# Leaf networks taken half by half, their routing for the first half inside the third sweep, the hand-over between their units, and the leaf mask summed in PSUM

## Reference, cut to the part around the change

The whole is a decoder of four layers on x (1024 tokens x 128) with a context of 6404 rows. Each layer adds a gated attention over the context and a gated feedforward. The change lies in layer 0, between its attention over the context and its feedforward, which is three leaf networks (q, k, v) and a softmax attention on their outputs. Each network sends a token down a tree of 15 nodes to one of 16 leaves, and each leaf has a two-layer net of width 64.

## Time and profile before

| | us |
|---|---|
| time, median of 3 runs | 3127.88 (3120.01 to 3132.72) |
| the profiled execution, its own time | 3128.37 |
| its span in the profile | 3126.4 |
| TensorE busy | 3009.3 (96%) |
| ScalarE busy | 2522.6 (81%) |
| VectorE busy | 494.3 (16%) |
| GpSimd busy | 205.8 (7%) |

### The profile page before, as it was taken

How to read it: one execution, slowest core, us unless ns; L and a number is a source line. 1 busy time by engine, 2 the same in 40 slices (tenths; PEclk the granted TensorE clock), 3 DMA queues, 4 the chain that set the end, 5 groups by cost and what they waited for, 6 DMA issues and landing times.

```text
span 3126.4 us, 54830 instructions
## 1 busy us (share of the span) xinstructions
PE 3009.3 (96%) x18636; PEld 1138.3 (36%) x18636; DVE 494.3 (16%) x1341; ACT 2522.6 (81%) x2892; POOL 205.8 (7%) x732
## 2 busy tenths in 40 slices
PE   5899999999989799999999999899899999999999
PEld 3333333323333523333333334666522222322256
DVE  2310010000122501100111013644300000100012
ACT  2699999999933299999999997322399999999963
POOL 3000000000000000000000001100000000000000
PEclk9899999999989999999999999999899999999999
DMA  6222121111240012112211124010011111111110
GB/s 161 65 63 74 47 68 52 37 37 57 62 105 0 14 53 64 60 58 73 66 37 39 53 66 124 21 46 1 3 37 37 37 37 46 54 38 36 37 39 8
DMA packets 166931, 157.25 MB, mean 50 GB/s; under 512 B 20776, under 2 KB 121628, under 8 KB 166748
## 3 DMA queue, kind: packets, MB, share of 16 engines
q1 hardware_dynamic: 159776, 149.27, 16.0%
q0 software_dynamic: 1088, 3.34, 0.3%
q10 hardware_dynamic: 5884, 2.08, 0.3%
HBM read 121.89 MB, written 32.91 MB: 50 GB/s over the span
## 4 chain that ended last, share of the span: by engine, by line
PE 92%; DVE 4%; issue 1%; SPq 1%; ACT 1%; POOL 1%; DMA 0%; ACTq 0%; DVEq 0%; POOLq 0%
PE PS L2243 40%; PE PS L2262 31%; PE PS L754 5%; PE PS L739 5%; PE PS L741 2%; PE PS L1050 2%; PE PS L1036 1%; PE PS L1513 1%; PE PS L1510 1%; SPq L1591 1%; PE PS L1037 0%; PE PS L1085 0%; PE PS L2223 0%; PE PS L2156 0%; PE PS L2229 0%
## 5 line engine op out<-in xcount | busy, mean ns | idle before, releaser
L2018 ACT ACTIVATE probs<-PS 128x1024 f32<-128x1024 f32 x2496 | 2283.2, 1234 | 41.7 <-PE PS L2262 36.7
L2243 PE MATMUL PS<-probs,vr 128*32 128x512 f32 (+1 forms) x9984 | 1327.4, 604 | 1.9 <-DVE accs L2488 1.9
L2262 PE MATMUL PS<-qs,kr 35*128 35x512 f32 (+2 forms) x4992 | 1067.2, 482 | 8.8 <-ACT probs L2018 3.4
L2262 PEld LDWEIGHTS PS<-qs,kr 35*128 35x128 f32 x4992 | 449.1, 184 | 1187.3 <-ACT probs L2018 819.1
L1849 POOL COPY vr<-vs 128x72 f32 (+1 forms) x624 | 157.8, 253 | 2694.6 <-PE PS L2243 2473.8
L777 ACT ACTIVATE probs<-PS 128x512 f32<-128x512 f32 x192 | 114.5, 598 | 272.0 <-PE PS L739 143.9
L2243 PEld LDWEIGHTS PS<-probs,vr 128*32 128x32 f32 x9984 | 197.3, 108 | 339.5 <-issue 272.2
L754 PEld LDWEIGHTS PS<-wide,probs 128*128 128x128 f32 x1280 | 151.5, 194 | 17.5 <-issue 16.7
L754 PE MATMUL PS<-wide,probs 128*128 128x128 f32 x1280 | 153.8, 277 | 0.5 <-DVE kf L812 0.5
L2488 DVE COPY accs<-PS 128x512 f32<-128x512 f32 x12 | 8.3, 692 | 782.8 <-PE PS L2229 782.8
L739 PE MATMUL PS<-xT,wide 128*128 128x512 f32 x224 | 106.7, 594 | 1.0 <-DVE probs L796 1.0
(11 more groups left out here) (313 smaller groups left out, 1203.2 us busy)
## 6 DMA issues: line engine op xcount, KB each, us to landing
kr<-key_pieces SPq DMA_DIRECT2D x1248, 64.0 KB
key_pieces<-kparts SPq DMA_DIRECT2D x172, 96.0 KB, 2.8
kr<-mask_strips SPq DMA_DIRECT2D x624, 4.0 KB
values<-kf SPq DMA_DIRECT2D x34, 216.0 KB, 4.1
vs<-values SPq DMA_DIRECT2D x2, 3672.0 KB, 16.9
c_T<-turned_context SPq DMA_DIRECT2D x18, 192.0 KB, 4.1
key_pieces<-probs SPq DMA_DIRECT2D x32, 96.0 KB, 3.2
c_in<-turned_context SPq DMA_DIRECT2D x16, 192.0 KB, 4.2
```

What stands on the lines that cost most here:

```text
L2018: sc.activation(prob[n % RING][:, :, q0:], PS[:, bank:bank + 2, q0:], ACT.Exp, scale=SCALE).then_inc(p_ready, 1)
L2243: last = te.matmul(PS[32 * j:32 * j + 32, 7, q0:], vr[s.buf(c)][:, at_v:at_v + 32], prob[(n + j // 2) % RING][:, j % 2, q0:], start=fresh, ...
L2262: last = te.matmul(o, kr[b][own, p, :], qs[own, T8 // 2 * s.hh + p, 512 * s.qh + q0:512 * s.qh + 512], start=True, stop=True)
```

```diff
-EARLY_AT = (0, 2, 5)
+EARLY_AT = (0, 3, 6)
...
-        fw1 = [wide32[:, S * n:S * n + S] for n in range(3)]
-        fw2 = [wide32[:, S * (3 + n):S * (4 + n)] for n in range(3)]
+        slots = wide32.rearrange("p (i h f) -> p i h f", i=T8, h=2)
+        FW_AT = (((0, 0), (2, 0)), ((4, 0), (0, 1)), ((2, 1), (4, 1)))
...
-        used = 4096
+        used = 0
 
         def scratch(shape):
 
             nonlocal used
             n = shape[0] * shape[1]
             used += n
-            return probs_flat[:, used - n:used].rearrange("p (a b) -> p a b", b=shape[1])
-
-        bits = scratch([NT * 3, NODES])
-        paths = [None] + [scratch([NT * 3, 2 ** l]) for l in range(1, DEPTH)]
-        leaf = scratch([NT * 3, 32])
-        leaf_T = wide32[0:96, 6 * S:7 * S]
-        leaf_Tb = wide32[0:96, 7 * S:7 * S + S // 2].bitcast(BF16)
+            return h_T[:, used - n:used].rearrange("p (a b) -> p a b", b=shape[1])
+
+        bits = scratch([NH * 3, NODES])
+        paths = [None] + [scratch([NH * 3, 2 ** l]) for l in range(1, DEPTH)]
+        leaf = scratch([NH * 3, 32])
+        leaf_T = [slots[0:96, 6, h, :] for h in range(2)]
+        leaf_Tb = [slots[0:96, 7, h, 0:256].bitcast(BF16) for h in range(2)]
+
+        def fw_chunk(net, layer, c):
+
+            i, where = FW_AT[net][layer]
+            return slots[:, i + c // 4, where, P * (c % 4):P * (c % 4) + P]
         hid = [probs_flat[:, 512 * r:512 * r + 512] for r in range(4)]
         qkv = [accs[:, n, :] for n in range(3)]
...
         def between_sp(sp, a, load_values):
             if a == 0:
-                for n, net in enumerate(NETS):
-                    sp.dma_start(fw1[n].rearrange("p (l h) -> p l h", l=LEAVES), t[f"L0_ffn_{net}_w1"].rearrange("l d h -> d l h")).then_inc(fw_in[n], 16)
-                    sp.dma_start(fw2[n].rearrange("p (c o) -> p c o", c=HC),
-                                 t[f"L0_ffn_{net}_w2"].rearrange("(c l) h o -> (l h) c o", c=HC)).then_inc(fw_in[n], 16)
+                for n, layer in ((1, 1), (2, 0), (2, 1)):
+                    for k in range(2):
+                        leaf_nets(sp, n, layer, k)
                 load_values()
             if a == 1:
                 for i in range(9):
@@ -641,6 +644,17 @@
             if a == 2:
                 for i in range(E3):
                     gelu_experts(sp, 1, i)
+
+        def leaf_nets(sp, n, layer, k):
+
+            i, where = FW_AT[n][layer]
+            dst = slots[:, i + k, where, :]
+            if layer == 0:
+                src = t[f"L0_ffn_{NETS[n]}_w1"].rearrange("l d h -> d l h")[:, LEAVES // 2 * k:LEAVES // 2 * (k + 1), :]
+                sp.dma_start(dst.rearrange("p (l h) -> p l h", h=64), src).then_inc(fw_in[n], 16)
+            else:
+                src = t[f"L0_ffn_{NETS[n]}_w2"].rearrange("(c l) h o -> (l h) c o", c=HC)[:, HC // 2 * k:HC // 2 * (k + 1), :]
+                sp.dma_start(dst.rearrange("p (c o) -> p c o", o=D), src).then_inc(fw_in[n], 16)
...
             v = nc.vector
-
-            v.memset(leaf[:, :, :], 0.0)
-            dve.wait_ge(f_node, 1)
-            ps = PS[:, 2, 0:NT * 3 * NODES].rearrange("p (n m) -> p n m", n=NT)
-            b3 = bits[:, :, :].rearrange("p (n m) k -> p n (m k)", n=NT)
...
+
+        def seam0_dve(dve, chain):
+
+            v = nc.vector
+            heads_dve(dve, chain, 0, 1, 0, 6)
+            heads_dve(dve, chain, 0, 1, 1, 7)
+            project_dve(dve, chain, 0, 1, 7)
+            ln_dve(chain, 1, 1)
+            leaf_dve(dve, chain, 1, 2)
+            leaf_turn_dve(dve, 1, 7).then_inc(f_leafT, 1)
+            dve.wait_ge(gram_ps, 1)
+            v.scalar_tensor_tensor(gram_v[:, :], b5[:, 4, :], gram[:, D:D + 1], PS[:, 3, 0:D], ALU.mult, ALU.add).then_inc(gram_sb, 1)
             dve.wait_ge(gram_ps, 2)
-            v.tensor_tensor(kv_sum[:, :], PS[:, 6, 0:D], kv_mask[:, :], ALU.mult).then_inc(gram_sb, 1)
-            for u in range(3 * 2 * HC):
-                dve.wait_ge(f_relu, u + 1)
-                v.tensor_tensor(hid[u % 4], hid[u % 4], PS[:, 2 + u % 2, :], ALU.mult).then_inc(f_masked, 1)
-
+            v.tensor_tensor(kv_sum[:, :], PS[:, 2, 0:D], kv_mask[:, :], ALU.mult).then_inc(gram_sb, 1)
+
+        def fff_dve(dve, chain):
+            v = nc.vector
...
+        def seam0_act(act, u):
+
...
+            if u == 3:
+                turn_act(act, 0, 6)
+            if u == 7:
+                ln_act(act, 1, 1, 6)
+
         def fff_act(act):
             sc = nc.scalar
-            act.wait_ge(f_leafT_ps, 1)
-            ps = PS[0:96, 4:6, :].rearrange("p b n -> p (b n)")
-            sc.activation(leaf_T, ps, ACT.Copy)
-            sc.activation(leaf_Tb, ps, ACT.Copy).then_inc(f_leafT, 1)
-            for u in range(3 * 2 * HC):
-                net, k = divmod(u, 2 * HC)
+            act.wait_ge(pv_done, SWEEPS[3].quads + 2 * SWEEPS[3].n)
+            for u in range(2 * 3 * HC):
+                h, net, c = u // (3 * HC), u // HC % 3, u % HC
                 act.wait_ge(f_up, u + 1)
                 if u >= 4:
                     act.wait_ge(f_out, u - 3)
-                col = B1_AT + HC * net + k // 2
+                col = B1_AT + HC * net + c
                 sc.activation(hid[u % 4], PS[:, u % 2, :], ACT.Relu, bias=cols_w[:, col:col + 1]).then_inc(f_relu, 1)
-                if k == 2 * HC - 1:
-                    act.wait_ge(f_net_ps, net + 1)
-                    b = 4 + 2 * (net % 2)
-                    sc.activation(qkv[net], PS[:, b:b + 2, :].rearrange("p b n -> p (b n)"), ACT.Copy).then_inc(f_net, 1)
+                if c == HC - 1:
+                    act.wait_ge(f_net_ps, u // HC + 1)
+                    sc.activation(qkv[net][:, cols(h)], PS[:, 4 + u // HC % 2, :], ACT.Copy).then_inc(f_net, 1)
+                seam0_act(act, u)
...
+        def nodes_pe(pe, h, bank):
+
+            for j in range(NH):
+                n = NH * h + j
+                last = nc.tensor.matmul(PS[:, bank, j * 3 * NODES:(j + 1) * 3 * NODES], xT[:, n * P:(n + 1) * P], cols_w[:, 0:3 * NODES], start=True, stop=True)
+            last.then_inc(f_node, 1)
+
+        def leaf_turn_pe(pe, h, bank):
+
+            pe.wait_ge(f_leaf, h + 1)
+            for j in range(NH):
+                last = nc.tensor.transpose(PS[0:96, bank, j * P:j * P + P], leaf[:, 3 * j:3 * j + 3, :].rearrange("p m l -> p (m l)"), ident[:, :])
+            last.then_inc(f_leafT_ps, 1)
+
+        def seam0_pe(pe, u):
+
+            te = nc.tensor
+            if u == 1:
+                heads_pe(pe, 0, 1, 0, 6)
+                heads_pe(pe, 0, 1, 1, 7)
+                te.matmul(PS[:, 3, 0:D], gram[:, 0:D], wv5[:, 4, :], start=True, stop=True).then_inc(gram_ps, 1)
+            if u == 3:
+                turn_pe(pe, 0, 1, 6)
+            if u == 4:
+                project_pe(pe, 0, 1, 7)
+            if u == 7:
+                ln_pe(pe, 1, 1, 6)
+            if u == 8:
+                pe.wait_ge(ln_xT, LN_COPIED[1, 1])
+                nodes_pe(pe, 1, 2)
+            if u == 11:
+                leaf_turn_pe(pe, 1, 7)
+            if u == 16:
+                pe.wait_ge(gram_sb, 2)
+                te.matmul(PS[:, 2, 0:D], wv5[:, 3, :], gram_v[:, :], start=True, stop=False)
+                te.matmul(PS[:, 2, 0:D], sum_bk[:, :], wv5[:, 4, :], start=False, stop=False)
+                te.matmul(PS[:, 2, 0:D], b5[0:1, 3, :], n_bv[0:1, :], start=False, stop=True).then_inc(gram_ps, 1)
+
         def fff_pe(pe):
             te = nc.tensor
-            pe.wait_ge(early_ev, EARLY_AT[0] + 2)
-            pe.wait_ge(ln_xT, LN_COPIED[1, 1])
-            for n in range(NT):
-                last = te.matmul(PS[:, 2, n * 3 * NODES:(n + 1) * 3 * NODES], xT[:, n * P:(n + 1) * P], cols_w[:, 0:3 * NODES], start=True, stop=True)
-            last.then_inc(f_node, 1)
-            pe.wait_ge(gram_sb, 2)
-            te.matmul(PS[:, 6, 0:D], wv5[:, 3, :], gram_v[:, :], start=True, stop=False)
-            te.matmul(PS[:, 6, 0:D], sum_bk[:, :], wv5[:, 4, :], start=False, stop=False)
-            te.matmul(PS[:, 6, 0:D], b5[0:1, 3, :], n_bv[0:1, :], start=False, stop=True).then_inc(gram_ps, 1)
-            pe.wait_ge(f_leaf, 1)
-            for n in range(NT):
-                last = te.transpose(PS[0:96, 4 + n // 4, n % 4 * P:n % 4 * P + P], leaf[:, 3 * n:3 * n + 3, :].rearrange("p m l -> p (m l)"), ident[:, :])
-            last.then_inc(f_leafT_ps, 1)
-            pe.wait_ge(f_leafT, 1)
-            n_units = 3 * 2 * HC
+            n_units = 2 * 3 * HC
 
             def up(u):
-                net, k = divmod(u, 2 * HC)
-                c, half = divmod(k, 2)
-                cols = slice(512 * half, 512 * half + 512)
-                if k == 0:
-                    pe.wait_ge(fw_in[net], 32)
+                h, net, c = u // (3 * HC), u // HC % 3, u % HC
+                if u % (3 * HC) == 0:
+                    if h:
+                        pe.wait_ge(f_leafT, 1)
+                    else:
```

(84 more changed lines are left out.)

## The result

The kernel after the change took 3103.67 us (median of 5 runs, 3098.40 to 3106.83) against 3123.49 us before (median of 5, 3120.01 to 3132.72). The ratio is 0.993, with a 95% interval of 0.9919 to 0.9942, so it is faster by 18 to 25 us. The profiled execution took 3106.83 us, with a span of 3105.2 us.

The account below looks back on a forecast made before the run. It took a serial hand-over of 24.7 us to bound the kernel there, then TensorE the units; 16.2, 3.3, 4 us and a halved copy, less 1 and 1.5, were put at 21, less 2 for disturbance: 3109 us, range 3102 to 3120.

Parts of the forecast that it names:

- half the last copy: At the end of the networks' units, the last accumulator copy of 1.03 us is halved.
- the turn of the second half: Between units, the turn for the second half's nodes queues on ScalarE behind a network's copy, costing 1.5 us.
- The exchange of the stretch for its work: Between fourth sweep and first unit, 24.7 us of hand-over give way to 8.5 us of TensorE work, saving 16.2 us.
- The clock in the first units: In the first 15 us of units, the clock stays up instead of 0.78, giving back 3.3 us.
- The mask in PSUM gives nothing by itself in a unit: In the leaf networks' units, bound by TensorE at 2.27 us each, moving the mask into PSUM as such gains nothing.
- The net boundaries: At two inner net boundaries TensorE waits some 2.5 us each; six shorter waits cost about 1 us together, saving 4 us.
- The start of the pipeline: At the start of the leaf networks' units, starting the pipeline costs some 1 us.
- The disturbance of the third sweep: In the sweep, extra matmuls and weight loads cost 2 us, besides about 1.5 us of TensorE work in the third sweep.
- The forecast's case for the other side: In the third sweep, weight and unrolled key loads delay keys half a microsecond in some forty chunks; time near 3145 us.

## Why the prediction was right in its main step and low in its size

The forecast was 3109 us, 18.9 us less than the first measurement of before. Measured were 3103.67 us against 3123.49, 19.8 us less, faster by over 0.5% as forecast, and inside the range of 3102 to 3120 us. The change's own effect in the traces is 22.2 us, 3 us more than forecast. The mechanism was right, and the step that failed is the pricing of the smaller terms, three of which were mis-sized: the third sweep was charged 3.5 us (1.5 us of work and 2 us of disturbance) and got 0.5 us longer; the waits at the net boundaries, where one network ends and the next begins, were to give back 4 us and gave 2.1; the start of the pipeline was charged 1 us and cost nothing that shows. The first and the last made the forecast too small and the middle one too large, so part of its closeness (18.9 us forecast, 19.8 us by the medians) is luck.

There is a slip in the sum too. The forecast's terms are 16.2 us for the hand-over less its work, 3.3 for the clock, 4 for the boundaries and 0.5 for half the last copy, less 1 for the start and 1.5 for the turn of the second half: 21.5 us, not 21, from which it took 2 us of disturbance. With the measured sizes they are 17.2 + 3.0 + 2.1 + 0.4 - 1.2 = 21.5 us with no disturbance to take off, and 0.7 of the 22.2 us belongs to no term.

**Main cause, shown.** The gain is the hand-over of the second half, which ran in front of the leaf networks' units as a serial chain of 24.7 us and now runs between them. With that hand-over alone put back in front of the units, the kernel took 3121.50 us against 3103.67, and the stage from the sweep's last accumulator copy to the first turn of v took 137.6 us against 121.5 with the change and 144.3 before: 16.1 of the stage's 22.7 us. The other 6.6 us stayed gained with that order put back, 3.8 of them because the chain then routes one half of the tokens only.

**The exchange of the stretch for its work: right.** The forecast put 24.7 us against 8.5 us of TensorE work, 7 us of that between units. Of the stage after the change, the 48 units take 2.23 us each and the six bias products 0.87, 112.2 us together. The stage's 121.5 us leave 9.3 us: 1.2 us for the turn of the second half (1.5 forecast), 0.5 us of waits for ReLUs, 0.7 us for the last copy, and by difference 7 us of hand-over work. Another 0.5 us is the lengthening of the third sweep, so 24.7 us were exchanged for 7.5, a gain of 17.2 us.

**The clock in the first units: right.** The forecast gave 3.3 us, from a granted clock of 0.78 over 15 us. With TensorE's waits in the old hand-over filled by matmuls on constants, the units took 115.5 us from the first one to the last copy, against 118.5: 3.0 us. After the change the granted clock is 1.00 through the first 26 us, where it was 0.67. The Trainium skill, "TensorE: Matmul & The Clock Gate", section "What's actually happening", says that the throttled level is the default and that activity releases it; the trace agrees: the clock was at 0.50 of full, so 1.2 GHz, from 884.7 us, when TensorE had been waiting, until 908.6 us, 6.9 us into dense units. The clock as a whole is worth at least 4.4 of the 22.7 us, measured with nearly all of the waits filled, and an estimated 6.2 us, since the added matmuls delayed that run by an estimated 1.8 us.

**The mask in PSUM gives nothing by itself in a unit: right.** With only the mask moved into PSUM in the kernel before, the stage took 142.8 us against 144.3, and units still followed each other every 2.28 us: TensorE sets their pace, and the multiplication was hidden beneath the next unit's pair of matmuls. The 1.4 us are the multiplications at the two boundaries between networks.

**The net boundaries: a gain that was oversized.** The forecast read 2.5 us lost at each of two boundaries, from two neighbouring lines of the chain of waits, and a saving of 4 us. The chain follows what released an instruction, and TensorE's own timeline shows it at work on the next unit's pair for 1.2 of these 2.5 us; idle were 1.33 us each. So 2.66 us became 0.5 (three waits of 0.18 us), a saving of 2.1 us.

**The start of the pipeline: a cost that didn't come.** The forecast charged 1 us. The first unit's pair of matmuls starts at 873.11 us, right where the sweep's last product ends, and the second unit's pair covers the first ReLU.

**The disturbance of the third sweep: a cost that didn't come.** The forecast laid 1.5 us of extra TensorE work in it and took off 2 us more for its matmuls and weight loads. It went from 186.61 to 187.11 us, 0.5 us in all; with the first half's nodes and leaf choice taken out again it took 186.57 us with the weight loads still there. So six loads of 256 KB and the written-out key loads cost nothing that shows, and the 1.7 us of matmuls (busy 1.1 us for the nodes, 0.6 us for the turn) are hidden but for 0.5 us; that they lie in the sweep's waits for exponentials was not tried by itself. The forecast's case for the other side, keys delayed by these loads and a time near 3145 us, is gone with this; nor does it add up, since half a microsecond in each of forty chunks is 20 us, and 20 us more on a forecast gain of 21 us ends near 3127 us.

**What the forecast didn't see.** The place of the first half's nodes and leaf choice is worth more than their length. Run behind the sweep, ahead of the first unit, they hold it back by 6.1 us, and the clock falls in that time and costs 3.4 us in the first units (7.0 us for what takes 3.6 us): 9.5 us, the stage at 131.1 us. This and the 16.1 us of the second half's hand-over can't be added, as the low clock in the first units is in both.

**The rest of the difference.** The two profiled spans differ by 21.2 us, made up of 22.7 us for the stage, 0.5 us back in the third sweep, 4.4 us that the execution after was ahead at the end of the second sweep, and 5.4 us that it lost behind the stage. The last two lie where nothing changed, with granted clocks that differ the same way (0.97 against 0.76 in 125 to 150 us; 0.66 against 0.80 in the 25 us where the next sweeps begin). The attention on the networks' outputs and what follows up to the next sweep is not where it was lost: it took 74.7 us after (994.67 to 1069.32) and 74.9 before (1021.30 to 1096.17).

## What to carry to other kernels

Where a stage is a serial chain over small pieces and the next is dense TensorE work, let the dense work begin on a half that is complete and put the other half's chain between its units; the gain is the chain's length less its TensorE time (here 24.7 less 7.5 us), and the clock comes on top, since TensorE hardly pauses (busy for 25.3 of 26 us). Read a suspected wait in the engine's own timeline before it is put into a sum: two neighbouring lines of the chain of waits may have work between them. Even a short preparation in front of the dense work can cost more than its length if TensorE waits in it (9.5 us for 6.1).

## What the runs showed of the hardware

A wait need not be long to bring TensorE's clock down. With a preparation of 6.1 us in front of the units, in which TensorE was idle from 879.7 to 882.5 us, the granted clock fell during that idle time, to 0.76 in the microsecond from 881 us, and came back at 891.8 us, 6.8 us into dense work. In the kernel before, with longer pauses, it fell at 884.7 us and came back at 908.6 us:

```profile
884.00:885.00 1.00, 0.00 (x0) 0.00 (x0) 0.96 (x5) 0.00 (x0) 0.00 (x0) 0.85 1.26 273
908.00:909.00 1.00, 1.00 (x3) 0.34 (x2) 0.32 (x1) 0.00 (x0) 0.00 (x0) 0.71 0.01 4
```

With the old hand-over's waits partly filled by matmuls on constants it fell at 874.7 us, 4.5 us after the end of the sweep, right behind the bare pauses of the heads, though TensorE worked for part of them. With those filled as well it still fell for 3.4 us (891.3 to 894.7), right behind 16 us in which TensorE was busy for 14.58. So added matmuls lessened the loss but didn't hold the clock throughout; after the change, with one pause of 1.17 us, it stayed at 1.00.
